# Weights laid out by the host, first-layer keys and values ahead of the normalised rows, 192-row latent products

**Profile.** One profiled execution on the slowest core, in us unless ns is written; L12 is line 12 of the kernel. 1 busy time (PEld: TensorE's weight loads), 2 busy tenths in 40 slices (PEclk: granted clock), 3 DMA queues, 4 the chain that ended last, 5 costly groups with the idle time before them and its releaser, 6 DMA issues.

```text
span 894.6 us, 15840 instructions
## 1 busy us (share of the span) xinstructions
PE 830.3 (93%) x5962; PEld 615.1 (69%) x5962; DVE 584.8 (65%) x1133; ACT 397.2 (44%) x883; POOL 452.7 (51%) x465
## 2 busy tenths in 40 slices
PE   7988879989898899999999999999999999999986
PEld 6656656889776667677666677676767767675545
DVE  3548854322358676577878778778777787776545
ACT  2358852222121454544544454454354454445441
POOL 3000004700040187768776876777776777566640
PEclk9889998999999899999999999999999999999998
DMA  9650024699610100000000100000000000000000
GB/s 196 207 190 23 3 67 173 217 330 320 226 51 5 36 1 11 18 11 6 22 10 1 32 11 1 10 23 11 10 22 10 6 11 11 1 16 10 1 14 11
DMA packets 42169, 52.30 MB, mean 58 GB/s; under 512 B 12230, under 2 KB 35704, under 8 KB 41836
## 3 DMA queue, kind: packets, MB, share of 16 engines
q1 hardware_dynamic: 41068, 49.63, 17.9%
q0 software_dynamic: 1024, 1.64, 0.6%
HBM read 45.80 MB, written 5.36 MB: 57 GB/s over the span
## 4 chain that ended last, share of the span: by engine, by line
PE 70%; DVE 13%; ACT 7%; issue 4%; DMA 4%; SPq 0%; POOL 0%; POOLq 0%; ACTq 0%; DVEq 0%
PE ps L1208 14%; PE ps L1220 11%; PE ps L1188 7%; PE ps L1127 6%; PE ps L1053 4%; PE ps L1132 3%; PE ps L1243 3%; DMA xs<-xs_scratch 3%; PE ps L1154 3%; PE ps L1005 3%; ACT sm L1478 2%; PE ps L1066 2%; DVE xyz L1960 1%; PE ps L904 1%; DVE xyz L1956 1%
## 5 line engine op out<-in xcount | busy, mean ns | idle before, releaser
L616 POOL TENSOR_TENSOR acc<-acc,pt 120x800 f32<-120x800 f32 (+1 forms) x157 | 299.0, 1905 | 92.0 <-ACT pt L1687 58.7
L1687 ACT ACTIVATE pt<-ps 120x400 f32<-120x400 f32 (+1 forms) x384 | 189.9, 505 | 220.0 <-PE ps L1208 209.2
L1989 DVE TENSOR_REDUCE nm<-ps 128x1 f32<-128x482 f32 (+1 forms) x336 | 213.7, 655 | 102.5 <-PE ps L1188 100.2
L1208 PE MATMUL ps<-qh,khl 128*120 128x400 f32 (+1 forms) x384 | 157.4, 410 | 10.0 <-ACT pt L1687 7.2
L1220 PE MATMUL ps<-pt,kv 120*64 120x400 f32 (+1 forms) x768 | 143.1, 508 | 0.0
L1188 PE MATMUL ps<-khl,qh 128*128 128x482 f32 (+1 forms) x336 | 131.6, 393 | 5.3 <-DVE nm L1989 4.6
L1208 PE MATMUL ps<-ql,kh 65*120 65x400 f32 (+1 forms) x384 | 133.9, 349 | 0.0
L1208 PEld LDWEIGHTS ps<-qh,khl 128*120 128x120 f32 (+1 forms) x384 | 70.7, 184 | 57.5 <-issue 31.0
L1220 PEld LDWEIGHTS ps<-pt,kv 120*64 120x64 f32 (+1 forms) x768 | 51.8, 138 | 65.2 <-issue 56.1
L638 POOL TENSOR_TENSOR rstd<-veps,mhalf 100x1 f32<-100x1 f32 (+2 forms) x20 | 13.4, 670 | 153.7 <-DVE veps L1821 109.6
L1208 PEld LDWEIGHTS ps<-ql,kh 65*120 65x120 f32 (+1 forms) x384 | 71.0, 185 | 5.1
(11 more groups left out here) (279 smaller groups left out, 1259.6 us busy)
## 6 DMA issues: line engine op xcount, KB each, us to landing
egu<-_L_ffn_gate_up_proj_dram SPq DMA_DIRECT2D x14, 1024.0 KB, 5.8
edn<-in_L_ffn_down_proj_dram SPq DMA_DIRECT2D x14, 512.0 KB, 6.8
spread<-inv_scratch SPq DMA_DIRECT2D x30, 100.0 KB, 2.7
craw<-in_ctx_dram SPq DMA_DIRECT2D x8, 360.0 KB
wo_n<-in_L_xattn_Wo_dram SPq DMA_DIRECT2D x1, 2048.0 KB, 11.5
wq_n<-in_L_xattn_Wq_dram SPq DMA_DIRECT2D x1, 2048.0 KB, 8.4
xs_scratch<-zero SPq DMA_DIRECT2D x1, 1792.0 KB, 9.8
xs<-xs_scratch SPq DMA_DIRECT2D x14, 128.0 KB, 6.0
```

The lines of the kernel that those rows point to most:

```text
L616: nc.gpsimd.tensor_tensor(total[r, :, :], before[r, :, :], pt[j % PT_BUF][r, :, :], ALU.add).then_inc(p_added, 1)
L1208: last = mm(ps[0:key_rows(t), k % 2, 0:HT], lhs[:, keys], rhs[:, HT * a:HT * a + HT], start=first, stop=not first)
L1687: nc.scalar.activation(pt[j % PT_BUF][0:rows, k % 2, :], ps[0:rows, k % 2, 0:HT], ACT.Exp).then_inc(p_ready, 1)
L1989: nc.vector.tensor_reduce(nm3[0:w, i, n:n + 1], ps[0:w, 3 + m % 2, 0:MN], AX.X, ALU.max).then_inc(m_reduced, 1)
```

**Old kernel.**

| what | value |
| --- | --- |
| median of 3 runs | 892.38 us (891.75 to 900.38) |
| profiled execution, its own time | 896.36 us |
| its span in the profile | 894.6 us |
| PE busy | 830.3 us (93%) |
| DVE, POOL, ACT busy | 584.8, 452.7, 397.2 us |
| mean granted TensorE clock | 0.974 |
| PE share of the chain that ended last | 70% |

**Computes.**

```python
x = x + _L0_xattn_ref(_layernorm(x, axis=-1), ctx_512, L0_xattn_Wq, L0_xattn_Wkv_expand, L0_xattn_Wout)
x = x + _L0_ffn_ref(_layernorm(x, axis=-1), ...)
x = x + _L1_xattn_ref(_layernorm(x, axis=-1), ctx_512, ...)
x = x + _L1_ffn_ref(_layernorm(x, axis=-1), ...)

# _L0_xattn_ref
qp = q @ Wq.T
kv = latent_kv @ Wkv_expand.T
...
# _L0_ffn_ref: one expert for each token
gate, up = jnp.split(jnp.einsum('eth,ehf->etf', xr, gate_up_proj), 2, axis=-1)
routed = jnp.einsum('etf,efh->eth', up * jax.nn.silu(gate), down_proj)
shared = jax.nn.silu(x @ shared_gate_w) * (x @ shared_up_w) @ shared_down_w
...
# _L1_xattn_ref
q_hk = (hidden_q @ Wq.T).reshape(Bv, Sv, H, K)
q_big = jnp.einsum('bshk,hkq->bshq', q_hk, w_kc_q)        # 192 for each head
q_big = _apply_rope(q_big, ...)
kv_r = _apply_rope(kv_c, ...)
q_r = jnp.einsum('bshq,hqr->bhsr', q_big, W_qr)
k_r = jnp.einsum('bld,hdr->bhlr', kv_r, W_kr)
attn = softmax(jnp.einsum('bhsr,bhlr->bhsl', q_r, k_r))
ctx_c = jnp.einsum('bhsl,bld->bhsd', attn, kv_r)
ctx_lat = jnp.einsum('bhsd,hkd->bhsk', ctx_c, w_kc_kv)
return ctx_lat.transpose(0, 2, 1, 3).reshape(Bv, Sv, H * K) @ Wo.T
```

**Patch.** The host gives every weight in the layout in which it is used, so that the kernel turns none; each expert's weights come as one block of 12 KB for each partition. The layer-0 keys and values are multiplied first, as soon as their own inputs are there; x is loaded and normalised in two halves. The latent products make the 192 distinct rows of each head; six copies from SBUF to SBUF then spread them into the three blocks. The quantised ternary weights are written where they are used. The softmax sums of layer 1 are made as four blocks of 200 columns and leave in one transfer. The warm-up matmuls at the start fall from 22 to 20, the 5 after the weight turns are gone, and the 14 and 18 near the end stay.

```diff
-            dst = fw[:, :].rearrange("p (r n) -> p r n", r=2 if i == 2 else FC)
-            sp.dma_start(dst, (fg, fu, fd)[i].rearrange("(r p) n -> p r n", p=128)).then_inc(ld_f, 16)
+            sp.dma_start(fw[:, :], ternary_w[i]).then_inc(ld_f, 16)
...
-            sp.dma_start(egu[t % EBUF][:, :, :], gate_up[bass.ds(e, 1)].rearrange("a (c p) n -> p (a c) n", p=128)).then_inc(ld_e[t % EBUF], 16)
-            sp.dma_start(edn[t % EBUF][:, :, :], down[bass.ds(e, 1)].rearrange("a (m p) n -> p (a m) n", p=128)).then_inc(ld_e[t % EBUF], 16)
+            sp.dma_start(ew[t % EBUF][:, :], expert_w[bass.ds(e, 1)].rearrange("a p n -> p (a n)")).then_inc(ld_e[t % EBUF], 16)
...
-            for a in range(2):
-                sp.dma_start(inv[u % 2][RP * a:RP * a + RP, :],
-                             sums[u % 2][CD * a:CD * a + 1, :].rearrange("a (p n) -> a p n", p=RP)).then_inc(sums_spread, 16)
+            sp.dma_start(inv[u % 2][:, :],
+                         sums[u % 2][0:3 * HS + 1:HS, :].rearrange("a (p n) -> a p n", n=RN)).then_inc(sums_spread, 16)
...
+            half = B // 2
+            sp.dma_start(x_sb[:, 0:half, :], x[:, 0:half, :]).then_inc(ld_x[0], 16)
+            sp.dma_start(ctx0T[:, :], ctx0_t).then_inc(ld_kv0, 16)
+            sp.dma_start(wkT[:, :], wkv_t[:, 0:D]).then_inc(ld_kv0, 16)
+            sp.dma_start(wvT[:, :], wkv_t[:, D:2 * D]).then_inc(ld_kv0, 16)
+            sp.dma_start(x_sb[:, half:B, :], x[:, half:B, :]).then_inc(ld_x[1], 16)
+            sp.dma_start(wqT[:, :, :], wq_t).then_inc(ld_wq0, 16)
+            sp.dma_start(wkrT[:, :, :], wkr_t).then_inc(ld_st1, 16)
+            sp.dma_start(wqrT[:, :, :], wqr_t).then_inc(ld_st1, 16)
+            sp.dma_start(kckv_n[:, :, :], kckv_t).then_inc(ld_wo, 16)
+            sp.dma_start(woT[:, :, :], wo_t).then_inc(ld_wo, 16)
+            sp.dma_start(kcq_n[:, :, :], kcq_t).then_inc(ld_st2, 16)
+            for i in range(2):
+                sp.dma_start(wq1_n[i][:, :, :], wq1_t[:, GH * i:GH * i + GH, :]).then_inc(ld_st2, 16)
+            sp.dma_start(woutT[:, :, :], wout_t).then_inc(ld_w0, 16)
+            sp.dma_start(routerT[:, :, :], router_t).then_inc(ld_w0, 16)
             sp.dma_start(ropeq[:, :, :], rope_q).then_inc(ld_rope, 16)
+            sp.wait_ge(st_kept_v, ST_A)
+            sp.wait_ge(st_kept_a, ST_A)
+            for dst, src, j, k in ((0, 96, 1, 0), (32, 0, 1, 2), (64, 32, 1, 2), (96, 0, 1, 0), (64, 32, 2, 0), (96, 64, 2, 0)):
+                sp.dma_start(amat[dst:dst + 32, :, j, :], amat[src:src + 32, :, k, :]).then_inc(ld_amat, 16)
             sp.wait_ge(set_up, SET_UP)
             sp.dma_start(xs_dram.rearrange("(t p) d -> p t d", p=TR),
                          zero[:, :].unsqueeze(1).to_broadcast([TR, NT, D])).then_inc(xs_cleared, 16)
-
-            sp.wait_ge(st_product, ST_A)
-            sp.dma_start(wq1_n[:, :, :], wq1.rearrange("(h k) d -> k h d", k=QK)).then_inc(ld_st2, 16)
-            sp.wait_ge(st_product, ST1)
+            sp.wait_ge(kv0_kept, 4 + B)
+            sp.wait_ge(q0_kept_a, 2)
...
-            for n, src in ((0, wq_n), (2, wout_n)):
-                if n == 2:
-                    o = job_bank(1)
-                    for r in range(4):
-                        last = turn(o[0:CD, 128 * r:128 * r + 128], wkv_n[:, r, :], ident[:, :])
-                    last.then_inc(w_turned, 1)
-                o = job_bank(n)
-                for c in range(DC):
-                    for r in range(DC):
-                        last = turn(o[:, (DC * c + r) * 128:(DC * c + r + 1) * 128],
-                                    src[:, r, 128 * c:128 * c + 128], ident[:, :])
-                last.then_inc(w_turned, 1)
-            pe.wait_ge(ld_ctx0, 16)
-            for n in (3, 4):
-                o = job_bank(n)
...
+            pe.wait_ge(ld_kv0, 48)
+            for n in range(2):
+                for g in range(NG // 2):
+                    mm(ps[:, 2 * n + g, 0:HT], wkT[:, 128 * g:128 * g + 128], ctx0T[:, HT * n:HT * n + HT],
+                       start=True, stop=True).then_inc(kv0_done, 1)
+            for b in range(B):
+                mm(ps[0:S, 4 + b // 2, D * (b % 2):D * (b % 2) + D], ctx0T[:, S * b:S * b + S], wvT[:, :],
+                   start=True, stop=True).then_inc(kv0_done, 1)
+            def turn_xn(j):
                 pe.wait_ge(xn_ready, 2 * j + 2)
...
+                pe.wait_ge(kv0_kept, j + 1)
                 for c in range(DC):
                     for i in range(2):
...
+                        last = turn(ps[:, j, (2 * c + i) * S:(2 * c + i + 1) * S],
                                     xn[:, 2 * j + i, 128 * c:128 * c + 128], ident[0:S, 0:S])
...
+                last.then_inc(xn_turned, 1)
+            def queries0(n, g):
+                pe.wait_ge(xn_kept, 2 * n + 2)
+                pe.wait_ge(kv0_kept, 4 + 2 * (2 * n + g) + 2)
+                for c in range(DC):
+                    last = mm(ps[:, 4 + 2 * n + g, 0:HT], wqT[:, c, 128 * g:128 * g + 128], xnT[:, c, HT * n:HT * n + HT],
+                              start=c == 0, stop=c == DC - 1)
+                last.then_inc(q0_done, 1)
+            turn_xn(0)
+            turn_xn(1)
+            pe.wait_ge(ld_wq0, 16)
+            queries0(0, 0)
+            queries0(0, 1)
+            turn_xn(2)
+            turn_xn(3)
+            queries0(1, 0)
+            queries0(1, 1)
...
-            def stage_turn(i):
-                pe.wait_ge(st_kept, i)
-                o = ps[:, 4 + (i + 1) % 2, :]
-                if i < ST_A:
-                    for j in range(2):
-                        h = 4 * i + 2 * j
-                        for k in range(2):
-                            at = QB * j + QB // 2 * k
-                            last = turn(o[:, at:at + QB // 2], wqr_n[:, k, h:h + 2, :].rearrange("q h r -> q (h r)"),
-                                        ident[0:QB // 2, 0:QB // 2])
-                else:
-                    if i == ST_A:
-                        pe.wait_ge(ld_wo, 32)
                     for a in range(2):
-                        h = pair_head(i - ST_A, a)
-                        for r in range(DC):
-                            last = turn(o[:, (DC * a + r) * 128:(DC * a + r + 1) * 128],
-                                        wo_n[:, r, QK * h:QK * h + QK], ident[:, :])
-                last.then_inc(st_turned, 1)
...
-            def stage_product(i):
-                pe.wait_ge(st_kept, i + 2)
-                if i >= 2:
-                    pe.wait_ge(st_product_kept, i - 1)
-                if i < ST_A:
-                    if i == 1:
-                        pe.wait_ge(s0_masked, 1)
-                    for j in range(2):
-                        for k in range(3):
-                            for e in range(2):
-                                r = slice(RD * e, RD * e + RD)
-                                last = mm(ps[:, ST_BANK[i % 2] + e, (3 * j + k) * CD:(3 * j + k + 1) * CD], lxyz[i % 2][r, j, k, :],
-                                          wkrT[r, 2 * i + j, :], start=True, stop=True)
-                else:
-                    o = ps[:, 6 + i % 2, :]
-                    for a in range(2):
-                        h = pair_head(i - ST_A, a)
-                        last = mm(o[CD * a:CD * a + CD, 0:D], kckv_n[:, h, :], woT[i % 2][:, a, :], start=True, stop=True)
...
+            def latent_product(i):
+                pe.wait_ge(q0_kept_a, i + 1)
+                pe.wait_ge(q0_kept_v, i + 1)
+                for j in range(NH // 4):
+                    pair = NH // 4 * i + j
+                    for at, q0, n in ((0, 0, 128), (NH // 4 * CD, 128, QB - 128)):
+                        for e in range(2):
+                            r = slice(RD * e, RD * e + RD)
+                            last = mm(ps[0:n, 4 + 2 * i + e, at + CD * j:at + CD * j + CD], wqrT[r, pair, q0:q0 + n], wkrT[r, pair, :],
+                                      start=True, stop=True)
+                last.then_inc(st_product, 1)
+            def out_product(i):
+                pe.wait_ge(st_kept_a, i // 2 + 1)
+                pe.wait_ge(st_kept_v, i // 2 + 1)
+                for j in (2 * i, 2 * i + 1):
                     for a in range(2):
...
+                        h = pair_head(j, a)
+                        last = mm(ps[CD * a:CD * a + CD, 4 + i, D * (j % 2):D * (j % 2) + D], kckv_n[:, h, :], woT[:, h, :],
+                                  start=True, stop=True)
                 last.then_inc(st_product, 1)
 
...
+            pe.wait_ge(ld_st1, 32)
+            for i in range(ST_A):
+                latent_product(i)
+            pe.wait_ge(ld_wo, 32)
+            for i in range(ST_B):
+                out_product(i)
...
-            def turn_ternary(n):
-
-                i, half = n // 2, n % 2
-                pe.wait_ge(w_scaled, i + 1)
-                if n >= 2:
-                    pe.wait_ge(fq_kept, n - 1)
-                else:
-                    pe.wait_ge(rope_done, 2)
```

(126 more changed lines are left out.)

277 lines of the change are left out of this document (72 added, 205 removed).

**Predicted.** TensorE was taken to set the time until the layer-0 attention loop, whose step is set by exponents and turns. Sum: 892.4 - 27 (prologue) - 5 (experts) - 4 (ternary turns) = 856 us, between 846 and 867.

**After the run.** The kernel now needs 3.2% less time.

The changed kernel took 869.37 us (median of 4 runs, 866.09 to 869.82), the kernel before 895.23 us in its 4 runs of the same comparison. The ratio is 0.9677, with a 95% interval of 0.9635 to 0.9719: 3.2% faster, 28.8 us by the ratio. The profiled executions, 894.6 and 868.1 us of span, stand 26.5 us apart. The forecast was a gain of 36 us. Ratios are made from executions within 1.5% of the fastest of their kernel and medians from all of them, which matters in the last two rows of the table of experiments, where 10 of the 19 executions of the kernel before stand outside.

The account below looks back on a forecast made before the run.

Parts of the forecast that it names:

- the 9 us forecast behind the prologue: After the layer-0 loop starts: 5 us from one transfer per expert, 4 us from dropping the ternary turns.
- The prologue, forecast 27 us: Everything before the layer-0 attention loop, set by TensorE: the loop was to start 27 us earlier.
- The forecast's own sum: New prologue: turning from about 12 us, turns, queries and copies 9, first scores 1, latent products 3, output products 5: 30 us.
- the 3 us allowed for the weights: Second-layer query weights, some 9 MB into the stream, land at about 33 us, not 30, and may hold the first step.
- The turns of the normalised rows: Prologue: with x arriving in halves, turning starts at about 12 us.
- The weight products: Prologue, second-layer weights: latent products with copies 3 us, output products 5 us.
- keys and values out of the chain: Prologue: the change takes the key and value products out of TensorE's chain; no separate size given.
- shorter work meets less of it: Rows of 35 to 60 us had a granted clock of 0.73; a shorter prologue meets less low clock; no size given.
- Expert weights in one block: Experts: one long transfer per expert removes most of TensorE's 7.3 us wait for slot rows: 5 us.
- Ternary turns: Before the second layer's first softmax: removing bf16 turns of ternary weights, 3.7 us of TensorE plus copies, gains 4 us.
- The main loop: Some 600 us; stays as it was because its matmuls are nearly the same.
- The late sums: Rival: rearranged sums stall TensorE 2.5 us in each of 16 units, 40 us, giving 896 us; slower given 0.02.

Follow-up runs that it names:

- the last two rows of the table of experiments: Changed kernel with keys and values behind queries and the old weight-product stage: 0.9933 to the kernel before; the same with x whole: 1.0025.

**Why the prediction was right in its direction and nearly in its size, and where it missed.**

**The outcome.** The forecast was 36 us of gain, from 892.4 to 856 us, between 846 and 867. Measured were 3.2%, 28.8 us. On the base of 892.4 that is 863.6 us, inside the range; the median itself, 869.37 us with the kernel before at 895.23 in the same comparison, lies 2.4 us above it. Of the 9 us forecast behind the prologue, 1.7 came in the profiled pair.

**The main cause.** The gain is the shorter prologue, on the path that TensorE sets. The second set of layer-0 scores begins at 35.48 us in place of 60.26, 24.8 us earlier, and the time fell by 26.5 us in the profiled pair. It was shown by undoing: with three parts of the prologue put back (second-layer weights turned on TensorE with three latent blocks, layer-0 keys and values behind the queries, x loaded and normalised whole) and all else of the change kept, those scores were back at 58.40 us and the ratio to the kernel before at 1.0025 (0.9971 to 1.008), against 0.9677 of the change. What lies behind those scores hardly changed: from there to the end the kernel before took 834.3 us, the one after 832.6, and four of the six kernels with something put back 832.8 to 833.1 (the other two 838.0 and 839.8).

**The prologue, forecast 27 us, measured 24.8.** Direction and place were right, and the size nearly, in part by luck. The forecast's own sum ended at 30 us. It then took 33 us, since the second-layer query weights would land only then and might hold the second scores. They landed at 29.4 us and held nothing: the products that use them began at 38.38 us and waited for VectorE's masking. (The forecast's 9 MB at 328 GB/s are 27 us, not 33.) The scores began at 35.48 us, 5.5 later than the sum, and the 3 us allowed for the weights hid over half of that. The turns of the normalised rows were to start at 12 us and started at 14.62. The weight products took 10.3 us (24.31 to 34.64) where 8 were forecast, and 0.84 us passed before the scores, for which the sum had nothing. Turns, queries and copies took 8.8 us of the 9 forecast, the first scores 0.9 of 1.

**Why the turns start late.** The forecast had x in two halves let them start at 12 us. The first half landed at 7.02 us, but the program has VectorE take the second half's statistics first, and that half landed at 10.82; the first two normalised rows were ready at 13.49. (In the kernel before, 14.91 us, which the forecast took for the end of normalising, is the start of writing these rows; it ended at 19.30.) The forecast took keys and values out of the chain. They do stand in it, from 8.26 to 14.62 us, but all except 1.1 us of that is time that was idle otherwise. Put behind the queries they cost 8.5 us at the second scores and 9.7 us in the median (against the kernel with the ternary turns put back, on the same chip), and the turns began at 13.05. The stage of weight products, put back as it was, cost 9.2 us at the second scores. Both together cost 19.5 us, and x whole 3.45 more.

**The low clock.** The forecast said that shorter work meets less of it, without a term. It did meet less, but that this comes of its being shorter is not shown. In the kernel before TensorE was busy for 14.00 us on end at a clock of 0.51, inside the stage of weight products; in the kernel after the output products of that stage had a clock of 0.67 over 5.2 us. With the old stage in the new prologue it took 19.4 us at 1.00, where the kernel before took 25.5, and it took 19.4 us in the two kernels with more put back too. So the kernel before lost about 6 us there and the kernel after 1.7 (5.29 us for output products that took 3.60 at full clock in another kernel): about 4 of the 24.8 us are the clock's, and luck as far as the forecast goes. The same clock took some back. Between the start of the shared expert and the first expert tile the kernel after lost 3.2 us of its lead (31.7 us against 28.5). The other kernels bear this out: the mean clock of that stretch was 0.89 and 0.88 in the two that took 28.5 and 29.6 us (the kernel before and the one with keys and values behind), and 0.80 to 0.82 in the six that took 31.1 to 32.1. The low piece in three kernels with something put back: the stage of weight products; that, keys and values behind and x whole; keys and values behind alone.

```profile
120.90:133.50 12.60, 12.60 (x44) 9.11 (x45) 7.33 (x27) 1.99 (x3) 1.31 (x2) 0.52 0.00 0
```

```profile
134.70:147.00 12.30, 12.30 (x43) 8.96 (x44) 7.01 (x27) 2.00 (x3) 1.24 (x1) 0.50 0.00 0
```

```profile
118.80:127.50 8.70, 8.70 (x42) 6.04 (x43) 5.52 (x25) 1.99 (x3) 0.00 (x0) 0.70 0.00 1
```

The forecast had no term for that. The Trainium skill, TensorE: Matmul & The Clock Gate, section "HAM oscillation — how this bites in real kernels", says that waits of TensorE let its clock fall, and that the work after a wait then pays. The kernel with keys and values behind the queries agrees: idle from 8.6 to 13 us, then 0.51 for 7 us, and its first queries took 4.75 us where the next took 2.95. The 14 us of the kernel before do not follow such a wait: TensorE was busy throughout them, and for 4.08 of the 4.70 us ahead of them, at 1.00.

**Expert weights in one block, forecast 5 us, not shown.** This step failed. From the first expert matmul to the last output matmul the kernel before took 87.7 us, the one after 85.3. But the six other kernels with the same expert code took 83.5 to 89.7 us, and the mean of all seven, 86.3, is 1.4 below the one execution of before. Much of that spread goes with the clock: 83.5 and 83.9 us at a mean of 1.00, 85.3, 86.8 and 87.1 at 0.98, 87.7 and 89.7 at 0.96. The kernel before was at 0.98, so the like comparison is 86.4 against 87.7. The waits for slot rows, 7.3 us before, are still 5.5, and a slot-row transfer takes 6.6 us from issue to landing in the median, 6.2 before. The packets did halve, 41068 to 20368. The Trainium skill, DMA: Bandwidth & Descriptors, section "Rules for kernel authors", advises to join many small transfers into a large one; here that left the wait standing, because, as the order of the loads suggests, the slot rows still queue behind 1.5 MB of weights for each tile. That reason was not tried.

**Ternary turns, forecast 4 us, measured 1.2.** This term was about three times too large. With the turns put back alone the stretch from the experts to the first softmax of layer 1 took 50.8 us, as in the kernel before; the five other kernels without them took 49.6 or 49.7, at mean clocks of 0.97 to 1.00. TensorE was busy 2.3 us less and the stretch 1.2 us shorter, so about half of the turns had fitted into its waits. In the changed kernel's own profile even the 1.2 is missing (51.1 us): its TensorE was busy 1.5 us longer with the same records, at a clock of 0.97.

**The main loop, forecast unchanged, is.** It took 592.5 us before and 589.7 after, and 589.5 to 592.4 us in the six others, with the same code as after. The late sums that the forecast named as the way to a loss, 2.5 us in each of 16 units, would have made it 40 us longer.

**The sum.** In the profiled pair: 24.8 earlier at the second scores and still at the shared expert, 3.2 lost from there to the first expert tile, 2.4 gained over the experts, 0.3 lost before the softmax, 2.8 gained in the main loop: 26.5 us. The last four are within what the clock and the transfers vary from run to run; the first is the change, with about 4 us of clock in it.

**What to carry to other kernels.**

Products whose inputs come early belong into the time in which an engine waits for slower inputs: here all but 1.1 of their 6.4 us cost nothing, and TensorE's clock stayed at 1.00 over 13 to 20 us where with them put behind it was 0.51. Loading in halves helps only as far as the program also works in halves: here the first half's rows were written 5.7 us after it had landed, since the second half's statistics stood before them in VectorE's program. Before counting a removed piece of work as a gain, ask which wait ends last in its stage: here only what stood on the prologue's chain paid, and leaving out the ternary turns, 2.3 us of TensorE's busy time, paid 1.2 us. When all products of a stage fit into PSUM at once, they stop depending on how soon a busy engine copies them: with three blocks for each head that wait was 1.9 us, with 192 rows there was none.

**What the runs showed of the hardware.**

- The granted clock fell under a TensorE that was busy all the time (14.00 of 14.00 us at 0.51 in the kernel before). The same stage ran at 1.00 when it started 9.5 us earlier (stage put back alone), and also in the kernel with keys and values behind, the old stage and x whole, where it started at 39 us; there the stretch from 35 to 60 us, 0.73 in the kernel before, reads as below. What decides it stayed open.

```profile
35.00:60.00 25.00, 23.66 (x271) 16.94 (x269) 13.40 (x24) 15.14 (x50) 0.00 (x0) 1.00 0.37 127
```

- The same 40 warm-up records took 6.66, 7.58 and 7.18 us in three kernels that do nothing else before them.
- The second half of x, the fifth transfer in the queue and issued at 3.15 or 3.16 us in all, landed at 10.30 to 10.86 us in the four kernels whose second-layer weights come in the host's layout, and at 11.93 and 12.53 us in the two that load them unturned behind it. In the first 13 us 2.86 MB were moved in the kernel after and 2.06 MB in the one with the stage put back alone. What those later loads do to the earlier one was not tried by itself.
- One and the same expert stage took 83.5 to 89.7 us in seven kernels, the shorter the higher its mean clock (1.00 to 0.96); a change in it of under 3% can't be read from one profile of each.
